# Rings padded once, the slot table on ScalarE, and seven matmuls without a reader

## The chip, the cores and the metric

The kernel runs on one core of one Trainium2 chip. The metric is the device time of one execution in microseconds; lower is better. A core has TensorE (PE), VectorE (DVE), ScalarE (ACT), GpSimd (POOL) and SyncE (SP), which here only issues DMAs. Each engine runs its own program in order, and they wait for each other by semaphores.

## The reference

Eight layers in a row on a residual stream x of 8 x 256 tokens of width 128, each `x = x + f(layernorm(x))`:

```python
x = x + wide_attention(layernorm(x))       # a0: 8 heads of 128, rotary, causal
x = x + expert_choice_ffn(layernorm(x))    # f0
x = x + relative_attention(layernorm(x))   # a1: 16 heads of 8, relative shift
x = x + expert_choice_ffn(layernorm(x))    # f1
x = x + causal_attention(layernorm(x))     # a2: 16 heads of 8, causal mask
x = x + token_choice_ffn(layernorm(x))     # f2
x = x + l2_attention(layernorm(x))         # a3: q, k divided by their norms, temperature
x = x + token_choice_ffn(layernorm(x))     # f3
```

The two kinds of layer that the change touches, cut down:

```python
# expert choice: each of 8 experts takes its 256 best tokens of 2048
Sm = softmax(xf @ Wr + br); G, idx = top_k(Sm.T, 256)
mid = silu(xf[idx] @ W_up[group] + b_up)
y = zeros.at[idx].add(G * (mid @ W_down + b_down))
# causal and L2 attention: 16 heads of width 8, per batch of 256 tokens
scores = q @ k.T (scaled or normalised, masked when causal)
out = softmax(scores) @ v; return out @ Wo + bo
```

## The kernel before

The residual stream X stays in SBUF for the whole run (128 partitions, 16 tiles of 128 tokens). The eight stages run one after the other, each in blocks that end with a barrier of all engines. In a block every engine has a function that lists its work in order.

**Expert choice (f0, f1), function `expert_choice_ffn`.** Its first block normalises X, writes the normalised rows to HBM (SP, L2189, after its large loads of L2184), computes the router, and looks for each expert's threshold: the 256th largest probability. That search is 15 rounds of comparing 128 x 128 probabilities with three trials (DVE, L2264), summing the counts across partitions (PE, L2230), testing the sums (DVE, L2269) and making the next trials (DVE, L2279, L2283, L2285). The first 12 rounds stand in a loop of 4 turns with three rounds in each. Beside it POOL splits the probabilities into bf16 parts (L2204 to L2211) and then fills `slots_bf`, a table of the slot numbers 1 to 128, each repeated 16 times (L2212). SP at the end of its list waits for its stores and loads and then for the block's end (L2165). The second block reads `slots_bf` for the first time (DVE, L2339, waiting for `slots_set`), gathers tokens, runs the experts and adds their outputs.

**Causal and L2 attention (a2, a3), function `paired_attention`.** For each of 8 batches q and k are made with one channel of a head in one row, split into three bf16 parts (hi, mid, lo) and stacked, so that one bf16 matmul of 48 rows computes nearly fp32 scores. The stacks lie in two rings, `qT` and `kT`, of 4 batches; each ring has two sides of 64 rows: 48 rows of stacks (ROWS), 13 rows of zeros up to row 61 (NROWS), and 3 rows (up to WROWS) that hold the parts of the row maxima in `qT` and ones in `kT`. The zeros and the ones are the padding. The scores for the maxima read 61 rows, the transposed scores for the softmax all 64.

The work is laid out in turns `t` from -5 to 8 and 16 steps `n` in a turn. In turn t an engine works on batch t+4 (transposes of the normalised rows and the q, k projection on PE), t+2 (scores and their maxima), t+1 (v, maxima to rows), t (softmax) and t-1 (values and output). So batch 0 is projected in turn -4, batch 1 in turn -3, and the first scores stand in turn -2, together with the transposes of batch 2. One batch goes: DVE normalises (L1573), PE transposes (L1346), ACT copies (L1491), PE projects (L1358 causal, L1355 L2), in a3 ACT squares, POOL makes the factors, DVE scales and PE transposes again (L1365), ACT casts the hi part (L1506), DVE the rest (L1587), POOL mid and lo (L1662, L1664). SP writes each part to HBM (L1722) and reads the stacks back into the rings (L1728). The hi part of batch b is not cast before all of batch b-1's parts are in HBM (`written`). POOL makes the next batch's rstd (L1641) after the lo part of the batch before.

In `paired_attention` SP first reads back what f1 has summed (a2 only), then issues six padding DMAs (L1780: zeros and ones from small constant tiles, broadcast over the whole ring), then goes through the turns. PE waits for them (`kset`) ahead of the first scores. Both rings belong to the stage, so a3 pads its own again.

Of the kernel before, what the change touches and what calls it, by code (L numbers as in the profile page):

```python
# [7 lines left out]
P = 128  # L8
BATCH, SEQ, DM = 8, 256, 128
TILES = BATCH * SEQ // P  # L10
# [4 lines left out]
ALU = mybir.AluOpType  # L15
# [3 lines left out]
BF16 = mybir.dt.bfloat16  # L19
# [535 lines left out]
SLOT = 64  # L555
# [688 lines left out]
ROWS = SLOTS * HD  # L1244
SUMS = 3
WROWS = SLOT
NROWS = WROWS - SUMS
RING = 4
XRING = 6
NBANKS = 3  # L1250
SIDE = HEADS // 2
Q_SLOTS = {"hi": slice(0, 3), "mid": slice(3, 5), "lo": slice(5, 6)}
K_SLOTS = {"hi": slice(1, 6, 2), "mid": slice(0, 5, 4), "lo": slice(2, 3)}

def paired_attention(nc, stage, kind, X, ident, ident_bf, constants, weights, masks=None, J=None):

    causal, l2 = kind == "causal", kind == "l2"
    exp_scale = 1.0 if l2 else float(1.0 / np.sqrt(np.float32(HD)))
    with ExitStack() as ctx:  # L1260
        def sb(name, shape, dt=F32):
            return ctx.enter_context(nc.sbuf_tensor(f"{stage}_{name}", shape, dt))
# [3 lines left out]

        B = layernorm_buffers(sb) | {"mhalf": constants["mhalf"]}
        wqkv, wo, bo = (weights[name] for name in ("wqkv", "wo", "bo"))
        qT = sb("qT", [P, RING, SIDE, SEQ], BF16)
        kT = sb("kT", [P, RING, SIDE, SEQ], BF16)  # L1270
        ones = constants["ones"]
        wqk = sb("wqk", [P, 2, DM])
        xT = sb("xT", [P, XRING, SEQ])
# [10 lines left out]
        oU = sb("oU", [P, 2, SEQ])  # L1284
# [8 lines left out]
        if J is not None:  # L1293
            sums = sb("sums", [P, TILES, DM])
        S = semaphores(nc, stage, """dve_passed pool_passed stats var vareps rstd xn xn_T xT qk_mm hi rest mid lo written
            stacked0 stacked1 stacked2 stacked3 scores nmax msplit m3 m_tr mT m_written m_in0 m_in1
            scoresT expd v_mm v1 pv oU turned rinv o o_tr oT r x set wqk kset""")
        if causal:
            steps, tri = masks["steps"], masks["tri"]
            S |= semaphores(nc, stage, "kept")  # L1300
# [105 lines left out]
        def pe_step(pe, t, n):  # L1406
            if has(t):
                if n == 0:
                    pe.wait_ge(S[f"m_in{t % 2}"], 32 * (t // 2 + 1))
                wait_if(pe, S["expd"], GROUPS * t + n - 1)  # L1410
            if has(t + 2):
                if n == 0:
                    pe.wait_ge(S[f"stacked{(t + 2) % RING}"], 64 * ((t + 2) // RING + 1))
                wait_if(pe, S["nmax"], GROUPS * (t + 2) + n + 1 - NBANKS)
            if t == -2 and n == 0:
                pe.wait_ge(S["kset"], 96)
            for r in range(2):
                if has(t):
                    pe_scoresT(pe, t, n, r)
                if has(t + 2):  # L1420
                    pe_scores(pe, t + 2, n, r)
# [316 lines left out]
        with nc.Block() as block:  # L1738
            @block.tensor
            def _(pe):  # L1740
                for t in TURNS:
                    pe_turn(pe, t)

            @block.scalar
            def _(act):
                for a in range(2):
                    nc.scalar.copy(wqk[:, a, :].rearrange("p (e s r) -> p r s e", s=2, r=SIDE),
                                   wqkv[:, a * DM:(a + 1) * DM].rearrange("p (r s e) -> p r s e", s=2, e=HD)
                                   ).then_inc(S["wqk"], 1)
                for t in TURNS:  # L1750
                    act_turn(act, t)

            @block.vector
            def _(dve):
                if l2:
                    nc.vector.tensor_scalar(tinv[:].rearrange("p (s r) -> p r s", s=2), temp[:].rearrange("p (r s) -> p r s", s=2),
                                            float(HD), None, ALU.mult).then_inc(S["temp"], 1)
                    dve.wait_ge(S["temp"], 1)
                    nc.vector.reciprocal(tinv[:], tinv[:]).then_inc(S["temp"], 1)
                if J is not None:  # L1760
                    dve_join_first(nc, dve, X, J, sums, 2)
                for t in TURNS:
                    dve_turn(dve, t)
                    if J is not None and t == TURNS[0]:
                        dve_join_rest(nc, dve, X, J, sums, 2)

            @block.gpsimd
            def _(pool):
                for t in TURNS:
                    pool_turn(pool, t)  # L1770

            @block.sync
            def _(sp):
                if J is not None:
                    sp_read_sums(sp, J, sums)
                for s in range(2):
                    for of, to in (("zeros_bf", qT[SLOT * s + ROWS:SLOT * s + NROWS]), ("zeros_bf", kT[SLOT * s + ROWS:SLOT * s + NROWS]),
                                   ("ones_bf", kT[SLOT * s + NROWS:SLOT * s + WROWS])):
                        n = to.shape[0]
                        sp.dma_start(to.rearrange("p a b i -> p (a b) i"),  # L1780
                                     constants[of][:, None, :].to_broadcast([n, RING * SIDE, SEQ])).then_inc(S["kset"], 16)
                for t in TURNS:
                    sp_turn(sp, t)

# [283 lines left out]
    dve.wait_ge(J["joined"], 2 * n)  # L2068

def expert_choice_ffn(nc, stage, X, ident, J, args):

# [5 lines left out]
    with ExitStack() as ctx:  # L2080
# [84 lines left out]
        with nc.Block() as block:  # L2165
            @block.sync
            def _(sp):
                small = [(wr[:], args["Wr"]), (br[:], row_on_all(args["br"])), (same[:], args["same"]),
                         (earlier[:], args["earlier"]), (numbers[:], args["numbers"]), (iota[:], row_on_all(args["iota"])),
                         (steps_f[:], args["steps"].rearrange("(a r) n -> a r n", a=1).to_broadcast([P, ROUNDS, 3]))]  # L2170
                for dst, src in small:
                    sp.dma_start(dst, src).then_inc(S["loaded"], 16)
                large = [(bd[:], args["b_down"].rearrange("(a e) n -> a e n", a=1).to_broadcast([P, E, DM]))]
                large += [(wu[:, g, :], args["W_up"][g]) for g in range(E // 2)]
                for t, (f, m) in enumerate(FT):
                    large.append((wd[0:m, :, t, :], args["W_down"][:, f:f + m, :].rearrange("e f n -> f e n")))
                    large.append((bu[0:m, :, t:t + 1], args["b_up"][:, f:f + m, :].rearrange("g f a -> f g a")))
                large.append((x_d[0][:, :].rearrange("(p n) c -> p n c", p=P), X[:]))
                large.append((x_d[1][:, :].rearrange("(p n) c -> p n c", p=P),
                              nought[:, None, :].to_broadcast([P, TILES, DM])))  # L2180
                sp.wait_ge(S["cleared"], 3)
                for dst, src in large:
                    with nc.allow_non_contiguous_dma(reason="biases, one value to a partition"):
                        sp.dma_start(dst, src).then_inc(S["weights"], 16)  # L2184

                for c in range(CHUNKS):
                    sp.wait_ge(S["xn"], c + 1)
                    dst = z_d[:, :].rearrange("(p n) c -> p n c", p=P)[:, c * CT:(c + 1) * CT, :]
                    sp.dma_start(dst, B["xn"][:, c * CT:(c + 1) * CT, :]).then_inc(S["stored"], 16)  # L2189
                sp.wait_ge(S["stored"], 16 * CHUNKS)  # L2190
                sp.wait_ge(S["weights"], 16 * len(large))
                sp.wait_ge(S["loaded"], 16 * len(small))

            @block.gpsimd
            def _(pool):
# [13 lines left out]
                nc.gpsimd.tensor_copy(parts[:, :, :, 3], rest[:]).then_inc(S["parts"], 1)  # L2209
                pool.wait_ge(S["parts"], 3)  # L2210
                nc.gpsimd.tensor_tensor(parts[:, :, :, 4], rest[:], parts[:, :, :, 3], ALU.subtract).then_inc(S["parts"], 1)  # L2211
                nc.gpsimd.tensor_scalar(slots_bf[:], iota[:, :, None].to_broadcast([P, P, TILES]), 0.0, None, ALU.add  # L2212
                                        ).then_inc(S["slots_set"], 1)

            @block.scalar
            def _(act):
                act_router(nc, act, S, ps_x, zT)
                act.wait_ge(S["shifted_logits"], 1)
                nc.scalar.activation(prob[:], prob[:], ACT.Exp).then_inc(S["exps"], 1)

            @block.tensor
            def _(pe):
# [263 lines left out]
def network(nc, A, out):  # L2486

    with ExitStack() as ctx:
# [37 lines left out]
                nc.gpsimd.affine_select(out=ident[:], in_=ident[:], compare_op=ALU.not_equal, fill=1.0, base=0,  # L2526
                                        pattern=[[-1, P]], channel_multiplier=1)

        def ffn0(stage):
            expert_choice_ffn(nc, stage, X, ident, J, {k: A[k] for k in ("Wr", "br", "W_up", "b_up", "W_down", "b_down", "same",  # L2530
                                                                       "earlier", "numbers", "iota", "steps")})

        def ffn1(stage, out=None):
            args = {"gate": A["gate_w"], "expert_bias": A["expert_bias"], "w": A["experts"]}
# [41 lines left out]
                           pool_masks)  # L2576
        ffn0("f0")
        relative_attention(nc, "a1", X, ident, ident_bf, constants, narrow["a1"][0], J)
        ffn0("f1")
        paired_attention(nc, "a2", "causal", X, ident, ident_bf, constants, narrow["a2"][0], {"steps": steps, "tri": tri}, J)  # L2580
        ffn1("f2")
        paired_attention(nc, "a3", "l2", X, ident, ident_bf, constants, narrow["a3"][0])
        ffn1("f3", out)

# [60 lines left out]
```

## Time and profile before

| | |
|---|---|
| median of 3 runs | 1595.55 us (1595.55, 1584.27, 1596.2) |
| profiled execution | 1585.37 us, span 1583.7 us |
| PE busy | 1251.3 us, 79% (8778 matmul records) |
| PE weight loads busy | 805.1 us, 51% |
| DVE busy | 1002.1 us, 63% (3482) |
| ACT busy | 691.9 us, 44% (1587) |
| POOL busy | 507.1 us, 32% (746) |
| HBM | 80 GB/s over the span |
| granted PE clock, mean | 0.85 |

Times inside the trace are microseconds from the span's start. A line of a timeline gives the start, the duration, the engine, the line of the kernel, the operation, what is written `<-` what is read, the count, and in brackets how long the engine had been idle before and what released it.
### The profile page before, as it was taken

The numbers are of one execution on the slowest core, as the hardware profiler recorded it, in microseconds if no ns is written. First come the engines' busy times: TensorE is split into PE (matmuls) and PEld (weight loads), VectorE is DVE, ScalarE is ACT, GpSimd is POOL, SyncE is SP. The second block draws the span as 40 slices with busy tenths as digits, with TensorE's granted clock in tenths as the row PEclk, the third lists the DMA queues.
The fourth block names the chain that finished last, engine by engine and source line by source line (L and its number), as shares of the span: only waits on it lengthen the run. The fifth ranks groups of instructions, "written<-read, shape, count | busy, mean of one in ns | idle before, by whom it ended". The sixth has DMA issues, their size and how long they took to land. (4 is left out here: it accounts for less than half of the span.)

```text
span 1583.7 us, 28686 instructions
## 1 busy us (share of the span) xinstructions
PE 1251.3 (79%) x8778; PEld 805.1 (51%) x8778; DVE 1002.1 (63%) x3482; ACT 691.9 (44%) x1587; POOL 507.1 (32%) x746
## 2 busy tenths in 40 slices
PE   7889883364799999717269987999956888789998
PEld 5677663252455555516246644566632343356665
DVE  5877776824678877575256633766646774266666
ACT  6788781033777777302106552222211675332221
POOL 4534333281456556416436542000013320000000
PEclk9999996585799999856658986999975898689999
DMA  4000005033999999321564300000024340000001
GB/s 127 1 1 0 1 1 153 11 41 105 275 288 273 262 260 276 90 91 34 90 147 107 85 4 11 16 20 20 20 45 111 93 103 5 11 6 20 20 20 37
DMA packets 140363, 129.76 MB, mean 82 GB/s; under 512 B 12451, under 2 KB 133622, under 8 KB 139734
## 3 DMA queue, kind: packets, MB, share of 16 engines
q1 hardware_dynamic: 134614, 124.10, 29.2%
q0 software_dynamic: 5632, 4.20, 2.0%
q8 instruction: 61, 1.00, 0.3%
q14 instruction: 56, 0.46, 0.1%
HBM read 70.27 MB, written 56.10 MB: 80 GB/s over the span
## 5 line engine op out<-in xcount | busy, mean ns | idle before, releaser
L1915 ACT ACTIVATE f_act_h<-f_ps_a 128x512 f32<-128x512 f32 x136 | 81.2, 597 | 268.9 <-PE f_ps_a L1887 268.8
L1595 DVE TENSOR_REDUCE a_nmax<-a_ps_n 128x2 f32<-128x512 f32 (+1 forms) x256 | 150.1, 618 | 75.1 <-PE a_ps_n L1401 39.9
L1937 DVE SCALAR_TENSOR_TENSOR X<-f_ps_y,f_gate,X 128x128 f32<-128x128 f32 x544 | 153.0, 344 | 44.8 <-PE f_ps_y L1899 43.1
L1529 ACT ACTIVATE a_pT<-a_ps_w 128x512 f32<-128x512 f32 (+1 forms) x256 | 134.2, 545 | 106.0 <-PE a_ps_w L1386 104.8
L1899 PEld LDWEIGHTS f_ps_y<-f_w,f_hT 128*128 128x128 f32 x1088 | 143.9, 194 | 72.1 <-issue 60.4
L1172 POOL TENSOR_SCALAR a_sneg<-a_sneg,a_nmax 128x256 f32<-128x256 f32 x128 | 125.7, 983 | 98.9 <-DVE a_nmax L1081 98.8
L1899 PE MATMUL f_ps_y<-f_w,f_hT 128*128 128x128 f32 x1088 | 146.0, 278 | 7.8 <-DVE f_hT L1929 7.8
L1887 PE MATMUL f_ps_a<-f_zT,f_w 128*128 128x512 f32 x272 | 143.2, 609 | 0.0
L1888 PE MATMUL f_ps_b<-f_zT,f_w 128*128 128x512 f32 x272 | 141.9, 604 | 0.0
L1929 DVE TENSOR_TENSOR f_hT<-f_ps_b,f_act_h 128x512 f32<-128x512 f32 x136 | 94.0, 691 | 73.6 <-PE f_ps_b L1888 63.6
L1081 DVE CUSTOM_DVE_ANT_0 a_sneg<-a_ps_n,a_shifted 128x256 f32<-128x256 f32 x256 | 97.8, 420 | 44.6 <-PE a_ps_n L758 43.9
L354 POOL TENSOR_TENSOR a_qk<-a_by_cos,a_by_sin 128x512 f32<-128x512 f32 x64 | 81.8, 1278 | 125.6 <-DVE a_by_sin L347 109.8
L1396 PE MATMUL a_ps_n<-a_kT,a_qT 61*128 61x256 bf16 (+1 forms) x512 | 103.5, 296 | 15.9 <-DMA a_kT<-a_stacks 11.2
L930 ACT ACTIVATE a_pT<-a_ps_t 128x512 f32<-128x512 f32 x128 | 77.6, 608 | 57.6 <-PE a_ps_t L768 56.0
L1386 PE MATMUL a_ps_w<-a_qT,a_kT 64*128 64x256 bf16 (+1 forms) x512 | 90.6, 283 | 9.0 <-ACT a_pT L1529 6.9
L768 PE MATMUL a_ps_t<-ident,a_sneg 128*128 128x128 f32 x512 | 84.2, 289 | 3.8 <-ACT a_qT L908 2.5
L1888 PEld LDWEIGHTS f_ps_b<-f_zT,f_w 128*128 128x128 f32 x272 | 52.9, 194 | 67.2 <-issue 67.2
L921 ACT COPY a_psb<-a_ps_w 128x512 f32<-128x512 f32 x128 | 76.3, 597 | 14.7 <-PE a_ps_w L746 11.3
L343 DVE TENSOR_TENSOR a_by_cos<-a_ps_qk,wide_rot 128x512 f32<-128x512 f32 x64 | 43.7, 683 | 53.8 <-ACT a_swapped L332 53.6
L424 PE MATMUL a_ps_o<-a_v,a_pT 128*128 128x128 f32 x384 | 58.7, 289 | 22.3 <-ACT a_pT L415 22.3
L1433 PE MATMUL a_ps_o<-a_pT,a_v 128*32 128x256 f32 (+1 forms) x1024 | 72.3, 407 | 1.6 <-POOL a_pT L1681 0.9
L768 PEld LDWEIGHTS a_ps_t<-ident,a_sneg 128*128 128x128 f32 x512 | 55.6, 143 | 30.8 <-issue 21.9
(332 smaller groups left out, 2686.9 us busy)
## 6 DMA issues: line engine op xcount, KB each, us to landing
a_scr<-a_psb SPq DMA_DIRECT2D x64, 514.0 KB, 6.4
a_shifted<-a_scr SPq DMA_DIRECT2D x64, 512.0 KB, 6.9
f_w<-in_experts SPq DMA_DIRECT2D x34, 192.0 KB, 2.4
a_stacks<-a_hi SPq DMA_DIRECT2D x32, 192.0 KB, 2.3
a_qT<-a_stacks SPq DMA_DIRECT2D x32, 192.0 KB, 3.2
a_kT<-a_stacks SPq DMA_DIRECT2D x32, 192.0 KB, 4.3
a_stacks<-a_mid SPq DMA_DIRECT2D x32, 128.0 KB, 1.9
f_wd<-in_W_down SPq DMA_DIRECT2D x4, 512.0 KB
```

The costliest lines, as they stand in the source:

```text
L768: mm = nc.tensor.transpose(ps_t[m % 2][:, (2 * r + jt) * P:(2 * r + jt + 1) * P], sneg[:, m % RING_S, r, jt * P:(jt + 1) * P], ident[:])
L1081: taken = nc.vector.tensor_tensor_reduce(sneg[:, m % RING_S, r, :], ps_n[s][:, r, :], shifted[:, it, h, :], -exp_scale, BIG, ALU.add, ALU. ...
L1172: nc.gpsimd.tensor_scalar(of, of, nmax[:, it, hs[0]:hs[0] + 1], None, ALU.subtract).then_inc(S["less_a"], 1)
L1386: mm = nc.tensor.matmul(bank(ps_w[s])[:, r, q0:SEQ], kT[rows(s, WROWS), b % RING, h // 2, jt * P:(jt + 1) * P], qT[rows(s, WROWS), b % RIN ...
L1396: mm = nc.tensor.matmul(out, qT[rows(s, NROWS), b % RING, h // 2, it * P:(it + 1) * P], kT[rows(s, NROWS), b % RING, h // 2, 0:keys], star ...
L1529: nc.scalar.activation(pair_of(pT[:, jt, :, q0:SEQ], quad, s), bank(ps_w[s])[:, :, q0:SEQ], ACT.Exp, scale=exp_scale).then_inc(S["expd"], 1)
L1595: nc.vector.tensor_reduce(pair_columns(nmax[:, b % 2, it, :], quad, s), scores_bank(b, n)[:, :, 0:keys_of(it)], AX.X, ALU.max, negate=True ...
L1887: nc.tensor.matmul(ps_a[c % 2][:], w[:, k, 0, :], zT[:, tok], start=True, stop=True).then_inc(S["up"], 1)
L1888: nc.tensor.matmul(ps_b[c % 2][:], w[:, k, 1, :], zT[:, tok], start=True, stop=True).then_inc(S["up"], 1)
L1899: mm = nc.tensor.matmul(ps_y[c % 2][:, t, :], hT[:, c % 2, t * P:(t + 1) * P], w[:, k, 2, :], start=True, stop=True)
L1929: nc.vector.tensor_tensor(hT[:, c % 2, :], ps_b[c % 2][:], act_h[:, c % 2, :], ALU.mult).then_inc(S["gated"], 1)
L1937: added = nc.vector.scalar_tensor_tensor(x, ps_y[c % 2][:, t, :], gate[:, c * CT + t, bass.ds(e + k, 1)], x, ALU.mult, ALU.add)
```

## The change

Three edits. The rings become tensors of the whole program, padded by SP in f1's first block behind the stores of the normalised rows; a2 and a3 both use them, and each only waits for the one semaphore `padded`. The slot table is filled by ScalarE behind its exponential, in f0 and f1, instead of by POOL. In a2 and a3 PE runs seven fp32 matmuls of 128 x 384 into a PSUM bank (`ps_o`) that nobody reads before it is written anew; they stand ahead of turn -3.

```diff
+WARM = 7
...
-def paired_attention(nc, stage, kind, X, ident, ident_bf, constants, weights, masks=None, J=None):
+def paired_attention(nc, stage, kind, X, ident, ident_bf, constants, weights, rings, masks=None, J=None):
...
-        qT = sb("qT", [P, RING, SIDE, SEQ], BF16)
-        kT = sb("kT", [P, RING, SIDE, SEQ], BF16)
+        qT, kT = rings["q"], rings["k"]
...
             if t == -2 and n == 0:
-                pe.wait_ge(S["kset"], 96)
+                pe.wait_ge(rings["padded"], 96)
...
                 for t in TURNS:
+                    if t == -3:
+                        for _ in range(WARM):
+                            nc.tensor.matmul(ps_o[:, 0:3 * DM], ident[:], wqkv[:, 0:3 * DM], start=True, stop=True)
                     pe_turn(pe, t)
...
-                for s in range(2):
-                    for of, to in (("zeros_bf", qT[SLOT * s + ROWS:SLOT * s + NROWS]), ("zeros_bf", kT[SLOT * s + ROWS:SLOT * s + NROWS]),
-                                   ("ones_bf", kT[SLOT * s + NROWS:SLOT * s + WROWS])):
-                        n = to.shape[0]
-                        sp.dma_start(to.rearrange("p a b i -> p (a b) i"),
-                                     constants[of][:, None, :].to_broadcast([n, RING * SIDE, SEQ])).then_inc(S["kset"], 16)
...
@@ expert_choice_ffn, with the new argument sp_beside=nothing
                     sp.dma_start(dst, B["xn"][:, c * CT:(c + 1) * CT, :]).then_inc(S["stored"], 16)
+                sp_beside(sp)
                 sp.wait_ge(S["stored"], 16 * CHUNKS)
...
-                nc.gpsimd.tensor_scalar(slots_bf[:], iota[:, :, None].to_broadcast([P, P, TILES]), 0.0, None, ALU.add
-                                        ).then_inc(S["slots_set"], 1)
...
                 nc.scalar.activation(prob[:], prob[:], ACT.Exp).then_inc(S["exps"], 1)
+                act.wait_ge(S["loaded"], 16 * SMALL)
+                nc.scalar.copy(slots_bf[:], iota[:, :, None].to_broadcast([P, P, TILES])).then_inc(S["slots_set"], 1)
...
@@ network
+        rings = {name: ctx.enter_context(nc.sbuf_tensor(f"ring_{name}", [P, RING, SIDE, SEQ], BF16)) for name in "qk"}
+        rings["padded"] = ctx.enter_context(nc.semaphore("padded"))
+
+        def sp_padding(sp):
+            for s in range(2):
+                for of, ring, first, last in (("zeros_bf", "q", ROWS, NROWS), ("zeros_bf", "k", ROWS, NROWS), ("ones_bf", "k", NROWS, WROWS)):
+                    to = rings[ring][SLOT * s + first:SLOT * s + last].rearrange("p a b i -> p (a b) i")
+                    sp.dma_start(to, constants[of][:, None, :].to_broadcast([last - first, RING * SIDE, SEQ])
+                                 ).then_inc(rings["padded"], 16)
+
-        ffn0("f1")
+        ffn0("f1", sp_padding)
```

## Rows read from the trace of the kernel before

**Rows 1.** Timeline of f1's threshold search (start, duration, engine, line, operation).

```profile
678.80 0.35 DVE L2264 TENSOR_SCALAR_CACHE_REDUCE f_junk<-f_V,f_trial 128x128 bf16<-128x128 f32 x1
...
680.37 5.41 POOL L2212 TENSOR_SCALAR f_slots_bf<-f_iota 128x2048 bf16<-128x2048 f32 x1
680.45 3.61 DVE L2285 SCALAR_TENSOR_TENSOR f_found_f<-f_reached,f_steps_f,f_found_f 128x1 f32<-128x1 f32 x1
...
687.94 0.35 DVE L2264 TENSOR_SCALAR_CACHE_REDUCE f_junk<-f_V,f_trial 128x128 bf16<-128x128 f32 x1
...
693.13 0.35 DVE L2264 TENSOR_SCALAR_CACHE_REDUCE f_junk<-f_V,f_trial 128x128 bf16<-128x128 f32 x1
```

**Rows 2.** F0's first two turns grouped by line (count, busy us, mean ns, idle before).

```profile
L2285 DVE SCALAR_TENSOR_TENSOR f_found_f<-f_reached,f_steps_f,f_found_f 128x1 f32<-128x1 f32 x6 | 4.7, 780 | 0.0
```

**Rows 3.** ScalarE's groups over the span, two sizes of copy.

```profile
L921 ACT COPY a_psb<-a_ps_w 128x512 f32<-128x512 f32 x128 | 76.3, 597 | 14.7 <-PE a_ps_w L746 11.3 <-DMA a_scr<-a_psb 3.5
...
L908 ACT COPY a_qT<-a_ps_t 128x1024 bf16<-128x1024 bf16 x8 | 8.1, 1008 | 0.4 <-PE a_ps_t L699 0.4
```

**Rows 4.** Waits of SyncE's queue, 680 to 720 us (total us, times, longest).

```profile
SPq L2165 <- PEq L2165: 28.7, 1, 28.7
```

**Rows 5.** Timeline at the start of a2.

```profile
779.77 1.01 SPq L1780 DMA_DIRECT2D a_qT<-zeros_bf  x1
...
789.32 0.59 ACT L1506 CAST a_hi<-a_ps_b 128x512 bf16<-128x512 f32 x1 [2.16 <-PE a_ps_b L1358]
789.99 3.00 SPq L1780 DMA_DIRECT2D a_kT<-ones_bf  x1
...
791.46 1.15 POOL L1664 TENSOR_TENSOR a_lo<-a_rest,a_mid 128x512 bf16<-128x512 f32 x1
...
794.30 0.69 PE L1346 MATMUL a_ps_b<-ident,a_xn 128*128 128x128 f32 x2 [5.02 <-DVE a_xn L1573]
...
795.46 2.07 PE L1358 MATMUL a_ps_b<-a_xT,a_wqk 128*128 128x256 f32 x4 [0.46 <-ACT a_xT L1491]
...
801.40 0.59 ACT L1506 CAST a_hi<-a_ps_b 128x512 bf16<-128x512 f32 x1 [5.99 <-DMA a_stacks<-a_lo]
...
805.42 1.01 SPq L1722 DMA_DIRECT2D a_stacks<-a_lo  x2
...
808.64 1.71 SPq L1728 DMA_DIRECT2D a_qT<-a_stacks  x2
```

**Rows 6.** Timeline at the start of a3.

```profile
1176.52 1.12 PE L1365 MATMUL a_ps_b<-ident,a_qkn 128*128 128x128 f32 x4 [3.87 <-DVE a_qkn L1580]
...
1182.72 0.69 PE L1346 MATMUL a_ps_b<-ident,a_xn 128*128 128x128 f32 x2 [5.08 <-DVE a_xn L1573]
...
1193.05 0.60 PE L1396 MATMUL a_ps_n<-a_kT,a_qT 61*128 61x256 bf16 x2 [2.13 <-DMA a_kT<-a_stacks]
...
1197.26 0.69 PE L1346 MATMUL a_ps_b<-ident,a_xn 128*128 128x128 f32 x2 [3.61 <-DVE a_xn L1573]
```

**Rows 7.** Timeline at full clock: two fp32 matmuls of f2, a projection of a3.

```profile
1150.17 1.02 PE L1887 MATMUL f_ps_a<-f_zT,f_w 128*128 128x512 f32 x2
...
1151.03 0.59 PE L1888 MATMUL f_ps_b<-f_zT,f_w 128*128 128x512 f32 x1
...
1251.53 1.13 PE L1355 MATMUL a_ps_b<-a_wqk,a_xT 128*128 128x256 f32 x4
```

**Rows 8.** Stretches: length, busy us of PE, PEld, DVE, ACT, POOL, clock, DMA, GB/s.

```profile
806.50:826.00 19.50, 17.83 (x156) 13.04 (x157) 13.35 (x31) 2.28 (x5) 5.41 (x18) 0.50 0.60 149
974.00:979.60 5.60, 5.60 (x16) 3.43 (x16) 1.30 (x4) 2.11 (x3) 0.39 (x1) 0.50 0.01 3
1166.00:1170.00 4.00, 0.58 (x2) 0.29 (x2) 1.62 (x8) 0.62 (x2) 0.94 (x2) 0.67 0.32 43
1196.00:1239.00 43.00, 31.58 (x144) 13.25 (x146) 30.45 (x57) 11.87 (x43) 13.46 (x37) 0.50 0.38 95
1341.60:1365.20 23.60, 21.74 (x131) 8.29 (x121) 1.28 (x5) 10.49 (x24) 0.00 (x0) 0.50 0.01 2
```

More of the change, by code:

```diff
@@ L1296, in paired_attention @@
             stacked0 stacked1 stacked2 stacked3 scores nmax msplit m3 m_tr mT m_written m_in0 m_in1
-            scoresT expd v_mm v1 pv oU turned rinv o o_tr oT r x set wqk kset""")
+            scoresT expd v_mm v1 pv oU turned rinv o o_tr oT r x set wqk""")
         if causal:
@@ L2068, in dve_join_rest, with expert_choice_ffn @@
     dve.wait_ge(J["joined"], 2 * n)
-def expert_choice_ffn(nc, stage, X, ident, J, args):
+def expert_choice_ffn(nc, stage, X, ident, J, args, sp_beside=nothing):
     E = EXPERTS0
@@ L2527, in _, with ffn0 @@
                                         pattern=[[-1, P]], channel_multiplier=1)
-        def ffn0(stage):
+        def ffn0(stage, sp_beside=nothing):
             expert_choice_ffn(nc, stage, X, ident, J, {k: A[k] for k in ("Wr", "br", "W_up", "b_up", "W_down", "b_down", "same",
-                                                                       "earlier", "numbers", "iota", "steps")})
+                                                                       "earlier", "numbers", "iota", "steps")}, sp_beside)
         def ffn1(stage, out=None):
@@ L2578, in network @@
         relative_attention(nc, "a1", X, ident, ident_bf, constants, narrow["a1"][0], J)
-        ffn0("f1")
-        paired_attention(nc, "a2", "causal", X, ident, ident_bf, constants, narrow["a2"][0], {"steps": steps, "tri": tri}, J)
+        rings = {name: ctx.enter_context(nc.sbuf_tensor(f"ring_{name}", [P, RING, SIDE, SEQ], BF16)) for name in "qk"}
[7 more added lines that the diff above has]
+        ffn0("f1", sp_padding)
+        paired_attention(nc, "a2", "causal", X, ident, ident_bf, constants, narrow["a2"][0], rings, {"steps": steps, "tri": tri}, J)
         ffn1("f2")
-        paired_attention(nc, "a3", "l2", X, ident, ident_bf, constants, narrow["a3"][0])
+        paired_attention(nc, "a3", "l2", X, ident, ident_bf, constants, narrow["a3"][0], rings)
         ffn1("f3", out)
```

## The prediction

> **What bounds the kernel now.** One core runs eight stages one after the other, so a microsecond counts when it lies on the chain of its own stage. I read the timeline first, at each place that the diff touches, then the waits of SyncE's queue, then the busy time and granted clock of single stretches. The table of the profile says only that no engine is full over the whole span (PE 79%, DVE 63%).
>
> First place: the threshold search of the expert-choice FFN (f0, f1). DVE compares, PE sums, DVE decides, fifteen times in series, and nothing else bounds that block. A turn of three rounds takes 693.13 - 687.94 = 5.19 us, but the first turn takes 687.94 - 678.80 = 9.14 us [rows 1]. In it stands L2285, a one-column operation of 3.61 us; it begins 0.08 us after POOL has begun the slot table (L2212, 5.41 us). In f0 the six calls of the first two turns have a mean of 780 ns [rows 2]: with five at 0.21 the sixth is again 3.6 us. DVE is held up by POOL's copy, in both stages.
>
> Second place: the start of the causal attention (a2). SyncE issues six padding transfers from 779.77 to 792.99 us, while the first batch's hi part is ready at 789.91; its stacks go out behind them [rows 5]. The second batch's hi copy (801.40) waited for those stacks to be written, though its projection had ended at 797.53 [rows 5]. So here the queue is the bound.
>
> Third place: the start of the L2 attention (a3). The first scores run at 1193.05 after a DMA, but PE then goes on only at 1197.26, when the third batch's normalised rows arrive [rows 6]. They follow from batch 1's chain through PE, ACT, POOL and DVE, which has no DMA in it. The padding is hidden there.
>
> **The change part by part.**
>
> *Slot table from POOL to ScalarE.* Removed from POOL: two instructions of 5.41 us. Taken off DVE's path: 9.14 - 5.19 = 3.95 us in f1, and as much in f0 by rows 2, **7.9 us** together. Bounds: nothing, if ScalarE's copy holds DVE up in the same way, and 2 x 5.41 = 10.8. I take 7.9, since it is the measured lengthening. The table is added on ScalarE: copies of 512 and 1024 columns take 597 and 1008 ns [rows 3], 0.80 ns for a column more, so 2048 columns take about 1.8 us (an estimate; 5.4 if it is no faster than POOL). ScalarE has nothing else to do until the block ends some 30 us later, and the first reader of the table is in the next block. Cost nothing; without that cover it would be 1.8 us twice.
>
> The Trainium skill (SBUF — State Buffer, the section on its two separate sides) says that VectorE and GpSimd share one port pair, held for a whole instruction, while ScalarE waits for nobody. By the letter of that rule the held operation would have waited to the end of POOL's 5.41 us, and the gain would be about 10.5 us; the row ends 1.7 us sooner, and my sum keeps to the row.
>
> *Padding moved into f1.* SyncE issues it after f1's four stores of the normalised rows. SyncE waited 28.7 us there for the end of the block [rows 4]; less 13.2 us of issuing and the 3.95 us that the block gets shorter, 11.5 us are left. Cost nothing. If the transfers took over 24.8 us to issue, each microsecond more would be paid. In a3 the padding is simply gone, and saves nothing (third place). POOL issues no DMA in that block.
>
> *What a2 gains.* Without padding the hi stacks leave at 789.9. The lo part is ready at 791.46 + 1.15 = 792.6 [rows 5]; in batch 1 it took 808.64 - 805.42 = 3.2 us from the lo issue to the read-back, so batch 0's stacks are written at 795.9. The hi copy of batch 1 then waits for its projection alone and starts 0.12 us behind it, at 797.65 instead of 801.40: 3.75 us, before the next item. All that follows of batch 1 (lo issue 805.42, read-back 808.64) moves with it.
>
> *Seven matmuls without a reader.* They stand in PE's order after batch 0's projection and ahead of batch 1's transposes. Two fp32 matmuls of 512 columns start 0.86 us apart at full clock [rows 7], so 384 columns take 0.645 us, seven 4.5 us; at half clock 9.0. At both starts the clock is at 0.50. When does it rise? In the next stage it rose behind 5.60 us at 0.50 in which PE was busy throughout [rows 8]. If it takes as long here, the seven end after 5.6 + (9.0 - 5.6)/2 = 7.3 us. In a2 from 789.3 to 796.6, where batch 1's transposes could have begun at 794.30: 2.3 us late. The projection then takes 1.13 us at full clock instead of 2.07 [rows 5, 7], 0.94 back. Net cost 1.4. So **a2 gains 3.75 - 1.4 = 2.4 us** (bounds: 4.7 if the clock is up at once, minus 0.25 if it stays at half, 798.3).
>
> In a3 the seven begin at 1177.6 behind the transposes of 1176.52 and end at 1184.9; batch 1's transposes began at 1182.72 [rows 6]. 2.2 us late, 0.94 back: **a3 loses 1.3 us** (bounds: a gain of 0.9, a loss of 3.9).
>
> Does the clock stay up for the scores? After batch 1's projection PE waits for the stacks and for ScalarE, POOL and DVE. In the 4 us at the entry of a3, with PE busy 0.58 of them, the mean grant is 0.67, a third of them at full and the rest at half [rows 8]: it fell while PE waited. I take it as fallen again before the scores. Nothing more gained.
>
> The Trainium skill (TensorE: Matmul & The Clock Gate, HAM oscillation) says that bursts with waits between them begin throttled again each time. That speaks against the seven matmuls; by the opposite case the sum would be that of the first rival.
>
> *Sum:* 7.9 + 2.4 - 1.3 = **9.0 us**. The profiled execution took 1585.37 us (span 1583.7), which gives 1576.4. But the other three runs took 1584.27, 1595.55 and 1596.2: readings lie in two places, 12 us apart, and the median 1595.55 is the upper. The same sum on it gives 1586.6; on the mean of the four readings, 1590.35, it gives **1581.4**, my number.
>
> **The rivals.** (1) *The clock stays up.* The first turns of a2's scores ran 19.5 us at half clock with PE busy 17.83 and DVE 13.35; DVE is the floor, so at most 6.1 us. In a3, 43 us with DVE 30.45 and PE 31.58 [rows 8]: some third of the 12.5 that DVE leaves, 4 us. Sum 9.0 + 10 = 19 us, 1571. For it: those stretches do want PE. Against: the waits before them.
>
> (2) *The seven run at half clock throughout.* a2 gains nothing (-0.25), a3 loses 3.9: 7.9 - 4.2 = 3.7 us, 1586.7. For it: in a2 PE worked 17.83 of 19.5 us without a rise. Against: those are 61-row scores, and full fp32 matmuls raised the clock in 5.6 us.
>
> (3) *The stall of DVE stays,* because ScalarE's copy causes it too or because POOL was not its cause. Then 1.1 us remain, 1589. Against: the same coincidence in two stages.
>
> (4) *Slower: another long stretch at half clock.* At the end of a3, 23.6 us ran at 0.50 with PE 21.74 busy [rows 8]; there the clock is the bound, and such a stretch costs up to 11.8 us. The change shifts every later stage against the clock's own decisions, and may meet one stretch more, in an attention's last turns. It decides once more than 18 us at half clock with PE full are added, since half of them is the 9.0. Then -9.0 + 11.8 = 2.8 us slower, 1593. That two levels 12 us apart are among the readings speaks for it; nothing says that the shift goes this way.
>
> **How the numbers follow.** Forecast 0.58; rival 1: 0.10; rival 2: 0.12; rival 3: 0.05; rival 4: 0.12; others 0.03. The range goes from 19 us below the lower readings, 1566, to rival 4 on the mean, 1593. One per cent, 16 us, is what a measurement of this kernel can tell from no change. Faster by more needs rival 1, or the forecast with before measured at its upper place and after at its lower: 0.10 + 0.13. Slower by more needs rival 4 with luck against it: 0.04. Within: 0.73.
>
> **What would show it.** L2285 never above 0.25 us and the first turn of rounds at 5.2 us in both f0 and f1; ScalarE's table near 1.8 us; SyncE's wait at the end of f1's block near 11 us; in a2 the hi copy of batch 1 near 801.40 - 7.9 - 2.4 = 791.1 us; in a3 the transposes of batch 1 waiting for PE, not for DVE; the granted clock up during the seven and at 0.50 again when the scores begin. I am wrong if DVE still shows a long operation in the first rounds, or if the clock is up from the seven onward.

## The result and the profile after

The changed kernel takes 1572.68 us in the median (1564.01 to 1576.85, 19 runs), the kernel before 1584.32 us (1577.17 to 1596.2, 19 runs beside them). The ratio, which is that of the means, is 0.9911, with a 95% interval from 0.9888 to 0.9933: 14.1 us less, between 10.6 and 17.7. The two medians lie 11.6 us apart. The profiled execution took 1573.25 us against 1585.37, 12.1 us less.

I read the stages' lengths first, each from VectorE's first statistics to those of the next stage. They are worked out from the starts of these statistics (L126 in the FFNs, L1564 in a2 and a3, L1013 in a1) in the two timelines. The eighth xT copy is ScalarE's last copy of transposed rows in the stage (L1491): behind it come only an attention's last turns.

| stage | before us | after us | difference |
|---|---|---|---|
| f0 | 124.5 | 120.7 | -3.8 |
| a1, f2, f3, and all before f0 (untouched) | 939.9 | 936.4 | -3.5 |
| f1 | 123.2 | 119.0 | -4.2 |
| a2, to the eighth xT copy | 98.2 | 93.1 | -5.1 |
| a2, from there to its end | 84.4 | 89.6 | +5.2 |
| a3, to the eighth xT copy | 118.6 | 118.0 | -0.6 |
| a3, from there to its end | 94.7 | 94.7 | 0.0 |

a2's end, where nothing was edited, is 5.2 us longer, and the stages that the change doesn't touch are 3.5 us shorter: differences of this size appear in one execution without an edit.

The first lines answer to [rows 1, 2]: ScalarE's table, from the timeline of f1, then the calls of the one-column operation over both searches, minimum, median and maximum in ns, from that line's own view.

```profile
670.91 1.88 ACT L2217 CAST f_slots_bf<-f_iota 128x2048 bf16<-128x2048 f32 x1
...
L2283 DVE SCALAR_TENSOR_TENSOR f_found_f<-f_reached,f_steps_f,f_found_f x24: 210/215/216, 265.3 to 693.6; 128x1 f32<-128x1 f32 x24
```

The maximum was 3611 ns before and is 216 now. ScalarE's copy ends at 672.79, before the first round begins at 673.06. So no round of the search runs beside it. Four of VectorE's operations just ahead of the search do (f_V's copy and three before it), and they take 0.25 to 0.29 us each, as in the kernel before, where ScalarE was idle beside them.

The next lines show SyncE's queue in f1: the first and the last padding issue, and the wait at the end of the block, which answers to [rows 4].

```profile
678.98 1.02 SPq L2584 DMA_DIRECT2D ring_q<-zeros_bf  x1
...
688.57 2.78 SPq L2584 DMA_DIRECT2D ring_k<-ones_bf  x1
```

```profile
SPq L2162 <- PEq L2162: 14.7, 1, 14.7
```

14.7 us of the wait are left, so the block's end does not depend on the padding.

The start of a2 answers to [rows 5].

```profile
779.11 5.00 PE L1744 MATMUL a_ps_o<-a_wqkv,ident 128*128 128x384 f32 x14
779.35 0.59 ACT L1506 CAST a_hi<-a_ps_b 128x512 bf16<-128x512 f32 x1 [2.16 <-PE a_ps_b L1358]
...
784.34 0.20 PEld L1346 LDWEIGHTS a_ps_b<-ident,a_xn 128*128 128x128 f32 x2 [0.85 <-DVE a_xn L1573]
...
785.25 1.13 PE L1358 MATMUL a_ps_b<-a_xT,a_wqk 128*128 128x256 f32 x4 [0.46 <-ACT a_xT L1491]
...
786.41 0.58 ACT L1506 CAST a_hi<-a_ps_b 128x512 bf16<-128x512 f32 x1 [1.22 <-PE a_ps_b L1358]
...
790.50 0.28 PE L1396 MATMUL a_ps_n<-ring_k,ring_q 61*128 61x128 bf16 x1 [4.12 <-DMA ring_k<-a_stacks]
...
790.58 1.80 POOL L1685 MEMSET a_v<- 128x2048 f32 x1
...
790.66 1.87 DVE L1573 TENSOR_SCALAR a_xn<-X,a_mv,a_rstd 128x128 f32<-128x128 f32 x2 [2.26 <-POOL a_rstd L1641]
...
792.58 0.69 PE L1346 MATMUL a_ps_b<-ident,a_xn 128*128 128x128 f32 x2 [1.37 <-DVE a_xn L1573]
```

The seven matmuls run from 779.11 to 784.11, 5.0 us for 4.5 at full clock, and batch 1's rows are ready at 784.28. They cost batch 1 nothing. Its hi copy (786.41) now waits for the projection (1.13 us instead of 2.07); it stands 12.9 us after the stage's first statistics, where it stood 17.9 us after them before. Then PE waits again, and the third batch's transposes take 0.69 us as at half clock. One more thing is to be seen: the normalisation of the third batch takes 1.87 us for two tiles, beside POOL's memset of 1.80 us, where it takes 0.60 elsewhere. The kernel before has the same.

The start of a3 answers to [rows 6]; the granted clock around the seven and in a2's end answers to [rows 8] (length, busy us of PE, PEld, DVE, ACT and POOL, clock, DMA share, GB/s).

```profile
1165.92 6.14 PE L1744 MATMUL a_ps_o<-a_wqkv,ident 128*128 128x384 f32 x14
...
1171.90 0.38 PE L1346 MATMUL a_ps_b<-ident,a_xn 128*128 128x128 f32 x2
...
1172.74 1.13 PE L1355 MATMUL a_ps_b<-a_wqk,a_xT 128*128 128x256 f32 x4 [0.46 <-ACT a_xT L1491]
...
1185.19 0.69 PE L1346 MATMUL a_ps_b<-ident,a_xn 128*128 128x128 f32 x2 [5.80 <-DVE a_xn L1573]
```

```profile
776.00:779.00 3.00, 2.45 (x6) 1.77 (x7) 1.70 (x2) 0.37 (x1) 0.00 (x0) 0.50 0.00 0
779.00:789.00 10.00, 6.68 (x21) 3.52 (x20) 3.27 (x12) 1.54 (x3) 3.80 (x6) 0.96 0.62 157
779.80:789.90 10.10, 5.88 (x20) 3.11 (x18) 3.27 (x12) 1.10 (x3) 4.62 (x7) 1.00 0.71 176
789.00:795.00 6.00, 3.13 (x32) 2.43 (x32) 3.25 (x6) 0.37 (x1) 4.05 (x12) 0.58 0.78 208
789.98:795.00 5.02, 3.13 (x32) 2.43 (x32) 3.25 (x6) 0.37 (x1) 3.16 (x10) 0.50 0.72 200
866.62:956.21 89.59, 76.62 (x875) 45.38 (x873) 31.84 (x72) 43.61 (x113) 36.75 (x99) 0.79 0.11 26
```

In a3 the seven end at 1172.06, and the second batch's transposes start 0.7 us after their rows were ready (1171.16; 0.06 us before the change); the faster projection gives more than that back. In a2 the clock is at full from 0.6 us after the seven have begun, and back at half from 789.98, before the first scores (790.50), while PE waits for their stacks. The last row is a2's end: 89.59 us at a mean clock of 0.79. The same stretch before:

```profile
881.70:966.09 84.39, 70.54 (x872) 43.00 (x864) 31.70 (x73) 43.73 (x113) 37.08 (x100) 0.86 0.11 28
```

84.39 us at 0.86. The 5.2 us that a2's end lost in this execution go with the lower clock, and no part of the change stands there.

### The profile page after: what moved, and what is told of

The parts are those of the page before. It is cut to its first block and busy times, and to the rows that moved or that the text cites. A ratio compares the mean times of both kernels' runs of the same rounds, so it can differ in the third digit from the quotient of the medians.

```text
span 1571.5 us, 28736 instructions
## 1 busy us (share of the span) xinstructions
PE 1262.0 (80%) x8806; PEld 811.1 (52%) x8806; DVE 994.6 (63%) x3482; ACT 694.7 (44%) x1589; POOL 496.4 (32%) x744
## 5 line engine op out<-in xcount | busy, mean ns | idle before, releaser
L1396 PE MATMUL a_ps_n<-ring_k,ring_q 61*128 61x256 bf16 (+1 forms) x512 | 102.7, 294 | 9.5 <-DVE a_nmax L1595 4.6
L1386 PE MATMUL a_ps_w<-ring_q,ring_k 64*128 64x256 bf16 (+1 forms) x512 | 92.0, 288 | 8.5 <-ACT a_pT L1529 6.5
```

Source lines behind the costliest of these rows:

```text
L1386: mm = nc.tensor.matmul(bank(ps_w[s])[:, r, q0:SEQ], kT[rows(s, WROWS), b % RING, h // 2, jt * P:(jt + 1) * P], qT[rows(s, WROWS), b % RIN ...
L1396: mm = nc.tensor.matmul(out, qT[rows(s, NROWS), b % RING, h // 2, it * P:(it + 1) * P], kT[rows(s, NROWS), b % RING, h // 2, 0:keys], star ...
```

## The experiments

Ten kernels ran. Where a ratio is given, it is to the kernel before on the same chip, with its 95% interval. The search is measured from VectorE's copy of V to the second block's first table operation (38.6 us before, 34.7 after, in f0 as in f1). "xT 3" is ScalarE's third xT copy, counted from the stage's first statistics (a2: 24.8 before, 19.8 after; a3: 31.1 and 30.5). Four kernels have an a2 as before (the kernel before, e1_table, e5_twice, e6_fill): there xT 3 stands at 24.3 to 24.8 us, so 0.5 us in a2 tell nothing. In a3 it stands at 31.1 in all four.

**The table alone (e1_table).**

```diff
 # kernel before, in the first block of the expert-choice FFN
-                nc.gpsimd.tensor_scalar(slots_bf[:], iota[:, :, None].to_broadcast([P, P, TILES]), 0.0, None, ALU.add
-                                        ).then_inc(S["slots_set"], 1)
+                act.wait_ge(S["loaded"], 16 * SMALL)
+                nc.scalar.copy(slots_bf[:], iota[:, :, None].to_broadcast([P, P, TILES])).then_inc(S["slots_set"], 1)
```

> The kernel before with the slot table on ScalarE alone. Theory: POOL's 5.41 us copy held VectorE up and ScalarE's does not. The first turn of rounds falls from 9.14 to 5.2 us in f0 and f1, each stage is 3.9 us shorter in the profile, ratio near 0.995. Rival (ScalarE's copy holds VectorE up as well, or POOL was not the cause): the first turn stays near 9.1 us and the ratio is 1.000.

Ratio 0.995 [0.9924, 0.9975]; the search 34.7 us in both stages, f0 120.6 and f1 118.9 us long. The stall goes with POOL's copy: 3.9 us a stage. ScalarE's does not bring it back, but it also runs where no round of the search does.

**The rings alone (e2_rings).**

```diff
 # changed kernel
-WARM = 7
+WARM = 0
 # and the slot table on POOL again, as in the kernel before
```

> The kernel before with the rings padded once in f1, and nothing else. Theory: a2's third transposes of normalised rows start 3.7 to 5 us earlier counted from the stage's first statistics (24.1 us before), a3's stay (30.3 us), f1 is not longer. Ratio 0.997. Rival (the padding was hidden, or its transfers now lengthen f1): a2 unchanged or f1 longer, ratio 1.000 or more.

Ratio 0.9973 [0.9947, 0.9998]. In a2 xT 3 stands at 21.0 us instead of 24.8, in a3 at 31.1 as before; f1 is 123.2 us long as before. So 3.8 us in a2 (3.3 against the lowest of the kernels with an a2 as before), nothing in a3, and nothing lost in f1. Batch 1's hi copy stands 14.1 us after the first statistics, 3.8 us earlier than before.

**The seven matmuls alone (e3_seven).**

```diff
 # kernel before
                 for t in TURNS:
+                    if t == -3:
+                        for _ in range(7):
+                            nc.tensor.matmul(ps_o[:, 0:3 * DM], ident[:], wqkv[:, 0:3 * DM], start=True, stop=True)
                     pe_turn(pe, t)
```

> The kernel before with the seven matmuls without a reader alone, padding still in a2 and a3. Theory (they only warm the next projection, and the clock is down again before the scores): a2 unchanged, because its second batch waits for the padding anyway, a3 within 1 us, ratio 0.999 to 1.001. Rival (they keep the clock up for the first turns): the first three turns of a2 and a3 are shorter by some 10 us in all, ratio 0.994.

Ratio 0.9993 [0.9966, 1.002]. xT 3 stands at 24.3 us in a2, no earlier than without the seven, and in a3 at 30.2 against 31.1. The rival's 10 us (0.994) lie outside the interval.

**The changed kernel without the seven (e4_no_seven).**

```diff
-WARM = 7
+WARM = 0
```

> The changed kernel without the seven matmuls. Theory: a2's second batch has its hi copy at most 1 us later than with them (projection at half clock), a3 the same within 1 us, ratio to before 0.991 to 0.993, as the changed kernel. Rival (the seven matmuls bring a good part of the gain): ratio 0.995 or more, and the clock at full in fewer of a2's first turns.

Ratio 0.990 [0.9861, 0.9939], median 1568.59 us: no slower than with them. xT 3 at 21.0 us in a2 and 31.1 in a3, so with the seven it is 1.2 and 0.6 us earlier; in a2 that is a little over the 1 us that I had written. The medians show nothing of it, and the rival's ratio of 0.995 lies outside the interval. This kernel's profiled execution was its slowest run, 1582.53 us, and shows why one execution can't settle microseconds here; a2's end in it:

```profile
869.03:965.15 96.12, 83.06 (x874) 48.23 (x872) 31.75 (x72) 43.80 (x113) 37.33 (x101) 0.70 0.11 27
```

96.12 us at a clock of 0.70, with the same work. Over eleven executions of different kernels, all those here but e9_tail, a2's end gave, clock and us: 0.70 and 96.1; 0.75 and 92.5; 0.79 and 89.6; 0.82 and 87.5; 0.84 and 86.0; 0.87 and 85.3 (mean of two); 0.86 and 84.4 (four of them, the kernel before and one without the seven among them). That spread of 11.7 us is nearly as large as the whole gain, and it does not follow the edits. The stretch up to the eighth xT copy has a spread too: with both rings padded in f1 it takes 93.1, 94.9 and 95.7 us in a2 with the seven ahead of turn -3, and 96.7, 96.6 and 93.2 without.

**POOL's copy done twice (e5_twice).**

```diff
 # kernel before, behind POOL's first copy (and the first reader waits for both)
+                pool.wait_ge(S["slots_set"], 1)
+                nc.gpsimd.tensor_scalar(slots_bf[:], iota[:, :, None].to_broadcast([P, P, TILES]), 0.0, None, ALU.add
+                                        ).then_inc(S["slots_set"], 1)
```

> The kernel before with POOL filling the slot table twice, one copy behind the other. Theory (POOL's copy holds VectorE up for as long as it runs, less what VectorE slips through): from the loop's input to the second block's first table operation 38.6 us become about 42.5 (3.9 more), in f0 and f1. Rival (something else in the first round is slow once, such as the loop's first pass): 38.6 us stay.

This kernel, like the next, ran once, in the profile. The search takes 42.4 us in both stages, 3.8 more. The timeline of f0 in this kernel:

```profile
265.05 5.41 POOL L2212 TENSOR_SCALAR f_slots_bf<-f_iota 128x2048 bf16<-128x2048 f32 x1
265.12 3.61 DVE L2288 SCALAR_TENSOR_TENSOR f_found_f<-f_reached,f_steps_f,f_found_f 128x1 f32<-128x1 f32 x1
...
269.46 1.03 DVE L2282 TENSOR_SCALAR f_base<-f_steps_f,f_found_f 128x3 f32 x1
...
270.55 5.37 POOL L2215 TENSOR_SCALAR f_slots_bf<-f_iota 128x2048 bf16<-128x2048 f32 x1
270.55 3.64 DVE L2286 SCALAR_TENSOR_TENSOR f_trial<-f_reached,f_steps_f,f_base 128x3 int32<-128x3 f32 x1
...
275.05 0.89 DVE L2282 TENSOR_SCALAR f_base<-f_steps_f,f_found_f 128x3 f32 x1
```

Each POOL copy has its own long VectorE operation, begun with it, and the second time it falls on another line (L2286). Cause and price are shown: 3.8 to 3.9 us of the search for a POOL copy of 5.4 us.

**A memset on POOL instead (e6_fill).** The table is on ScalarE.

```diff
 # e1_table, on POOL behind the last part
+                nc.gpsimd.memset(hot[:], 1.0).then_inc(S["slots_set"], 1)
```

> The table on ScalarE, and on POOL in its place a memset of 4096 bf16 elements that reads nothing from SBUF, into a buffer that is written anew later. Theory (VectorE is held up only while POOL reads SBUF): the search stays at 34.7 us. Rival (any POOL instruction on SBUF holds it up): 34.7 us plus about the memset's duration less 1.5 us.

The search takes 36.7 us, 2.0 more than 34.7: my theory falls, and the rival's 3.55 - 1.5 = 2.05 is met. But another operation waits than beside the copy:

```profile
264.79 3.55 POOL L2212 MEMSET f_hot<- 128x4096 bf16 x1
264.89 0.21 DVE L2286 SCALAR_TENSOR_TENSOR f_found_f<-f_reached,f_steps_f,f_found_f 128x1 f32<-128x1 f32 x1
...
265.82 2.55 DVE L2280 TENSOR_SCALAR f_base<-f_steps_f,f_found_f 128x3 f32 x1
```

The memset only writes. The two-input operation (L2286, two SBUF operands) passes in 0.21 us, and so do the comparisons (L2265), fp32 in and bf16 out, at 0.34 us; the one-input L2280, a tensor_scalar of fp32 from SBUF to SBUF, waits to the memset's end (268.37 and 268.34 us). Beside a copy both are held: the two-input one is let go 1.7 us before the copy's end, the one-input one, at 269.46, only at the end (270.49 and 270.46 us in the fence above).

**v1 set where VectorE is idle (e7_v1_early).** If a memset on POOL holds a tensor_scalar, the 1.87 us normalisation has the same cause.

```diff
 # changed kernel, POOL's turn
-                if t == -2 and n == 3:
+                if t == -4 and n == 0:
+                    pool.wait_ge(S["xn"], PER)
                     pool_set_v1(pool)
```

> The changed kernel with POOL's memsets of v1 moved from turn -2 to turn -4, behind VectorE's first normalisation, where VectorE is idle. Before and after, the third batch's normalisation takes 1.87 us beside the 1.80 us memset, 0.60 elsewhere. Theory (same hold-up as at the table): it takes 0.60 us, and the third transposes of rows start 1.2 us earlier in a2 and a3; ratio to before 0.990. Rival (that operation waits for something else): 1.87 us stay, ratio as the changed kernel.

Ratio 0.9908 [0.9872, 0.9944]. The longest single normalisation falls from 1801 to 441 ns, and in a3 xT 3 stands at 28.9 us instead of 30.5. In a2 it stands at 19.6, only 0.2 earlier, because this time the clock rose late, 3.6 us after the seven had begun:

```profile
783.50 6.47 PE L1745 MATMUL a_ps_o<-a_wqkv,ident 128*128 128x384 f32 x14
...
788.09 0.60 DVE L1573 TENSOR_SCALAR a_xn<-X,a_mv,a_rstd 128x128 f32<-128x128 f32 x2 [2.27 <-POOL a_rstd L1641]
...
789.81 0.38 PE L1346 MATMUL a_ps_b<-ident,a_xn 128*128 128x128 f32 x2
...
796.07 0.60 DVE L1573 TENSOR_SCALAR a_xn<-X,a_mv,a_rstd 128x128 f32<-128x128 f32 x2 [2.27 <-POOL a_rstd L1641]
```

```profile
783.50:787.00 3.50, 3.50 (x7) 1.98 (x6) 1.33 (x5) 0.59 (x1) 1.72 (x2) 0.50 0.47 132
787.20:793.80 6.60, 4.12 (x15) 2.30 (x13) 1.93 (x7) 0.96 (x2) 1.37 (x3) 1.00 0.69 165
```

The seven take 6.47 us. Batch 1's rows are ready at 788.69 and their transposes start 1.1 us later, behind the seven: the cost that I had forecast, at half its size. Over the ten times that the seven ran in profiled executions they took 5.00 to 6.47 us, and the clock rose 0.6 to 3.6 us after their start.

**Fillers in the last turns (e9_tail).** This one tries to keep the clock up in an attention's last turns, where the spread of 11.7 us came from.

```diff
 # changed kernel, at the end of each step of PE's turn
+                if t in (BATCH - 2, BATCH - 1) and n >= 1:
+                    if t == BATCH - 2 and n == 1:
+                        pe.wait_ge(S["nmax"], GROUPS * BATCH)
+                    filler = constants["k3"][:, 0, 0:8, :].rearrange("p h c -> p (h c)")
+                    nc.tensor.matmul(ps_n[0][:], ident_bf[:], filler, start=True, stop=True)
```

> The changed kernel with one more bf16 matmul of 128 x 512 without a reader in each of 15 steps of turns 6 and 7, in both attentions. In the profiles so far the end of a2 (from the last xT copy) took 84.4 us with 24 us at half clock and 96.1 us with 57, of a3 88.5 to 94.7 us with 16 to 32. Theory (the fall of the clock in these turns, where no scores are left, makes the scatter of the total): half clock below 15 us in both ends, a2's end about 82 us, ratio to before 0.985 or less, and less scatter. Rival (the matmuls cost more than the clock gives back, at 0.21 us each 12.8 us in all, or do not move the clock): ratio 0.993 or more.

Ratio 0.9958 [0.9926, 0.9991], against 0.9911 for the changed kernel: the rival's side of 0.993, though the two intervals just overlap. The runs spread over 17.7 us, no less than before. a2's end, then a3's, then a3's in e10_none, which has no fillers:

```profile
873.03:963.20 90.17, 77.88 (x899) 46.19 (x902) 31.79 (x72) 44.35 (x113) 37.46 (x101) 0.92 0.12 29
1281.66:1374.45 92.79, 78.30 (x721) 35.65 (x725) 37.98 (x73) 53.46 (x121) 7.34 (x25) 0.95 0.11 28
```

```profile
1272.57:1358.87 86.30, 69.23 (x696) 32.53 (x694) 37.98 (x74) 52.59 (x121) 7.31 (x25) 0.95 0.12 30
```

In a2's end the clock is at 0.92, the highest of all, as the theory had it, and the stretch still takes 90.17 us, not 82. In a3's end the two kernels have the same clock, and the one with fillers takes 6.5 us more. The fillers come with a high clock, and cost more than it gives.

**v1 early, no seven (e10_none), and the seven one turn later (e11_later).**

```diff
 # e7_v1_early; e10_none:
-WARM = 7
+WARM = 0
 # e11_later:
-                    if t == -3:
+                    if t == -2:
```

> The changed kernel with v1 set early and without the seven matmuls. With them the second batch's transposes in a2 had waited for PE to end the seven (xT 12.3 us after the stage's first statistics, 11.6 without). Theory (the seven bring the total nothing): ratio to before 0.986 to 0.990, third xT copy at 19.7 us in a2 and 29.8 in a3. Rival (the seven bring some us): 0.993 or more.

> The same with the seven matmuls one turn later, in PE's wait right ahead of the first scores. Theory (in turn -3 they raise the clock too early, and it is down again when the scores come): here the clock is at full in the first scores, half clock before the eighth xT copy falls from 54 us to under 40 in a2 and from 58 to under 50 in a3, ratio 0.985 or less. Rival (the clock falls within the scores anyway, PE being too little busy): half clock as before, ratio as the kernel without the seven or 1 us per stage worse, since they end after the third batch's rows are ready.

Ratios 0.9916 [0.9882, 0.9949] and 0.9914 [0.9887, 0.9941], medians 1567.64 and 1568.95 us. For e10_none xT 3 is at 19.7 and 29.7 us, as forecast, 1.3 and 1.4 us earlier than in e4_no_seven: that is what the memset cost. Its ratio lies between the theory's 0.986 to 0.990 and the rival's 0.993, and its interval holds both, so it doesn't tell them apart. For e11_later the profile meets the theory in part. Up to the eighth xT copy a2 takes 90.53 us at a clock of 0.80, 36 us of it at half clock (under 40 written); a3 takes 114.79 at 0.78, with 51 us at half clock (under 50 written). The first two rows are e10_none's, the others e11_later's:

```profile
776.66:869.82 93.16, 75.40 (x876) 51.76 (x880) 58.96 (x147) 35.27 (x90) 45.70 (x111) 0.73 0.46 118
1156.18:1272.57 116.39, 76.95 (x572) 35.95 (x576) 72.31 (x153) 47.54 (x147) 39.28 (x90) 0.71 0.38 91
```

```profile
778.24:868.77 90.53, 76.17 (x890) 51.94 (x891) 58.96 (x146) 35.26 (x90) 45.46 (x110) 0.80 0.46 119
1156.77:1271.56 114.79, 78.42 (x586) 37.95 (x590) 72.40 (x153) 47.54 (x147) 39.28 (x90) 0.78 0.38 93
794.30:804.30 10.00, 9.26 (x89) 5.96 (x87) 5.87 (x15) 0.96 (x2) 2.33 (x5) 1.00 0.72 173
804.50:814.50 10.00, 8.70 (x78) 6.24 (x77) 6.79 (x18) 1.32 (x3) 3.34 (x9) 0.50 0.52 132
```

That is 2.6 and 1.6 us less, in one execution of each. The last two rows show that the rival was right too: the first scores of a2 (from 797.75) do run at full clock, but from 804.4 the clock is at half again in the midst of them, with PE busy 8.70 of 10 us. The third batch is 0.7 and 0.8 us later than in e10_none (xT 3 at 20.4 and 30.5), since the seven now end behind its rows. The theory's ratio of 0.985 or less lies outside the interval; in the medians nothing is seen, each of the two intervals being 0.27% or more to either side. Neither kernel is shown to beat the changed one: all ratios from 0.990 to 0.992 overlap.

## Why the prediction was right, and where not

**Right on the whole.** Forecast 9.0 us less and 1581.4 us in a range of 1566 to 1593; measured 14.1 (10.6 to 17.7) less, 1572.68. The direction holds, and that it would be within 1%; the size was too small by a third, and 9.0 lies below the interval. The terms:

- *Slot table: 7.9 us forecast, 2 x 3.9 = 7.8 measured* (search 38.6 to 34.7, alone in e1_table too). The cause was right, shown by taking it away and by doubling it. ScalarE's copy took 1.88 us against 1.8 estimated, and is hidden. I set the Trainium skill (SBUF — State Buffer, SBUF: two separate sides) aside because L2285 ended 1.7 us before POOL's copy, and said that by its letter the gain would be 10.5 us. That was read too fast. The kernel before has this line too, in f1, behind [rows 1]:

```profile
684.78 1.03 DVE L2279 TENSOR_SCALAR f_base<-f_steps_f,f_found_f 128x3 f32 x1
```

It usually takes 0.22 us, and here it ends at 685.81, when POOL's copy ends at 685.78. So VectorE was held up to the copy's end, by two operations, and the 3.95 us hold both. e6_fill shows more of the rule: the skill counts a two-input VectorE operation as blocked only by a GpSimd operation that reads SBUF, and one in a two-port mode by any. Beside the memset the two-input one passed and the one-input one waited, which agrees, if the latter ran in such a mode; no view names the mode. What the runs contradict is that the two-input one is blocked for the whole copy: it went on after 3.61 us of 5.41. That ScalarE's copy holds nobody up is seen for the four short operations beside it; for the operations of the search it is not shown, since no round ran beside it.

- *Padding in f1: nothing, and nothing measured.* I forecast 11.5 us of slack and 14.7 were left. The row of 28.7 us was not the whole slack: SyncE had waited 2.6 us for its stores ahead of it, and that now lies under the padding. The issues took 12.4 us instead of 13.2.
- *a2: this is the term that was mis-sized.* 2.4 us forecast (bounds -0.25 and 4.7), 5.0 measured at xT 3 and at batch 1's hi copy, or 4.5 at xT 3 if the lowest of the kernels with an a2 as before is taken. So it lies at the upper bound. The queue's part, 3.75, was right (e2_rings: 3.8). The step that failed is "2.3 us late": I took the clock to rise 5.6 us after the seven had begun, from one row in f2, and had them last 7.3 us. In none of the ten times did it take so long: it rose 0.6 to 3.6 us in, and they lasted 5.00 to 6.47. In the profiled execution it rose 0.6 us in and they ended ahead of batch 1's rows, so that they gave 1.2 us instead of costing 1.4. In e7_v1_early it rose 3.6 us in, and batch 1 was 0.7 us later than without the seven (xT 2 at 12.3 us instead of 11.6). What sets the moment is not shown: in a2 PE had been busy 2.5 of the 3 us ahead of the seven each time, and the rise came 0.6 to 3.6 us in; in a3 it had been busy 0.9 of them, and the rise came 2.4 to 3.6 us in.
- *a3: a loss of 1.3 us forecast, a gain of 0.6 measured at xT 3,* from the same step: the transposes were 0.7 us late, not 2.2. That the padding was hidden there is shown by e2_rings (31.1 us both times).
- *The clock does not stay up: right.* It is at 0.50 when the scores begin, and e3_seven and e4_no_seven find no gain from the seven in the total; a gain or loss of some 4 us would lie within their intervals. The first rival's 10 us are out. The Trainium skill (TensorE: Matmul & The Clock Gate, HAM oscillation) says that bursts behind waits start throttled, and the trace agrees: PE waited 4.12 us for the first scores' stacks, and the clock was at half when they began.
- *The second rival* (half clock through the seven, 9.0 us) happened in none of the ten times; *the third* (the stall stays) is out by e1_table.
- *The fourth rival was half right.* More half clock in an attention's last turns did come, in a2 of the profiled execution: 89.6 us at 0.79 instead of 84.4 at 0.86. I priced such a stretch at half its length, 0.5 us for each us; the profiles give 96.1 - 84.4 = 11.7 us for 33 us more at half clock (56.9 and 24.0 us), about 0.36. And it belongs to the single execution, not to the change: the kernel before has such a scatter too, 19 us over its 19 runs. Nor are its readings in two places 12 us apart, as I had it from four: the 70 more beside the experiments fill the stretch from 1575 to 1593.

The level was also off for a plain reason. I worked from four readings with a mean of 1590.35; nineteen have a median of 1584.32. The 6 us between them are most of the distance from 1581.4 to 1572.68.

What stays open: why the clock falls in the last turns in some executions and not in others, what sets the moment at which it rises under the seven, and whether the seven bring anything. The terms add up to 7.8 + 5.0 + 0.6 = 13.4 us; the 14.1 of the ratio are within its interval of that.

## What to carry to other kernels

A VectorE operation of a few columns that takes microseconds, once, is worth a look at what POOL began just before it: here bulk POOL work on SBUF beside a serial VectorE chain cost more than half of its own duration (3.9 us for 5.4, 2.0 for 3.55), and an idle ScalarE did it for nothing ahead of the chain. Ask of bulk constant transfers at a stage's start whether they stand in the queue ahead of the first data; if an earlier stage leaves the queue idle, they are free there. Work without a reader that is to raise the clock helped only the matmuls right behind it here, and nothing of it was seen in the total. Where TensorE's clock alone moves the end of a stage by 12 us between executions, times of parts, counted from the start of the stage, tell the parts of a change apart, and spans do not.

## What the runs showed of the hardware

A POOL memset that reads nothing from SBUF holds a VectorE tensor_scalar of fp32 until the memset's end, even one of three columns (2.55 us for L2280), and lets an operation with two SBUF inputs pass (0.21 us). Beside a POOL copy of 5.4 us the operation with two inputs waits 3.6 us and the one-input one to the copy's end. The granted clock of one stretch of almost the same instructions, a2's end, ranged from 0.70 to 0.87 between executions, and its length from 96.1 to 84.4 us. Under the same seven fp32 matmuls the clock rose 0.6 to 3.6 us after their start; it fell to half in a wait of 4.1 us, and in e11_later also in the midst of scores with PE busy 8.7 of 10 us.
